# Gated cross-attention with a routed expert layer: setup order, the way to the first expert, place of the gate logits

## The edit

In the setup, group 0's scores alternate with the transposes of group 1, and the queries of group 1 come ahead of the transposes of the third weight. The bias term of group 0's first score tiles is added last instead of first, VectorE computes the bias after the first queries, and the statistics of group 1 come before them. In the bodies, the gate logits come ahead of the second value products on TensorE, and the gate ahead of the second lower context half on VectorE; the accumulator ring follows this order.

In the tail, the last group's x goes to x_in, loaded early, and GpSimd adds the base from there. VectorE normalises the second tile of the last group, copies half of its transposes and writes its last fields. The first W1 split of VectorE and the third W1 load move behind the wait for the scatters. Dummies are added between the gate logits, and those ahead of and between the first expert's transposes are fewer. ScalarE normalises the fourth row block instead of VectorE.

```diff
 TP_USES = [("PT", -1, 0), ("PT", -1, 1), ("PT", -1, 2), ("XT", 1, 0), ("XT", 1, 1),
    ("PT", -1, 3), ("H2T", -2, 0), ("PT", -1, 4), ("H2T", -2, 1)]
-ACC_USES = [("AV", -1, 0), ("Q", 1, 0), ("Q", 1, 1), ("AV", -1, 1), ("GATE", -2, 0), ("O", -1, 0), ("O", -1, 1),
+ACC_USES = [("AV", -1, 0), ("Q", 1, 0), ("Q", 1, 1), ("GATE", -2, 0), ("AV", -1, 1), ("O", -1, 0), ("O", -1, 1),
     ("CUM", -2, 0)]
...
     last, after, _ = tail_bodies(stages)
     last[0]()
-    after[0]()
+    bank, n = ring_use("tp", ((GROUPS - 3) // 2, (GROUPS - 3) % 2), "XT", 1)
+    sp.wait_ge(tp_full[bank], n + 1)
+    sp.dma_start(x_in[0][:, :, :], x_rows[:, (GROUPS - 1) * GT:GROUPS * GT, :]).then_inc(row_loaded[1], 16)
     last[2]()
-    sp.wait_ge(w1_ready, 1)
-    load_w1(sp, 0, 2, 0)
     after[2]()
...
         sp.wait_ge(first_loaded[j], 16)
     sp.wait_ge(xr_loaded[0], 16)
+    sp.wait_ge(w1_ready, 1)
+    load_w1(sp, 0, 2, 0)
     sp.wait_ge(w1_ready, 2)
...
                     pool.wait_ge(tgbo_made, 1)
                 pool.wait_ge(row_loaded[p1], (I[0] + (I[1] - 1) // 2) * 16 + 16)
             r = row[p1][:, t, 0:D]
-            pool.tensor_tensor(r, r, tgbo[:, :], ALU.add).then_inc(row_based, 1)
+            loaded = r
+            if is_fixed(I) and g1 == GROUPS - 1:
+                loaded = x_in[0][:, t, :]
+                if t == 0:
+                    pool.wait_ge(row_scattered[p1], (GROUPS // 2 - 1) * 32)
+                    pool.wait_ge(out_stored[p1], (GROUPS // 2 - 1) * 16)
+            pool.tensor_tensor(r, loaded, tgbo[:, :], ALU.add).then_inc(row_based, 1)
         def count():
...
         base_after(0)
+        base_after(1)
         scale_row()
-        base_after(1)
         scale_after()
         count()
         mix()
         dispatch()
-        *_, fields, send = end
-        fields()
+        *_, send = end
         send()
...
         _, _, _, _, h2T_copy_end, _, _, normalise2, _, gate_exponentials_end = end
         normalise2(0)
-        normalise2(1)
         gate_exponentials()
         h2T_copy_end(0)
-        h2T_copy_end(1)
         split1(1, 16)
         gate_exponentials_end()
...
-        for t in range(GT):
-            for q in range(2):
-                scores_out(t, q)
+        scores_out(0, 0)
         xnT_upper(0)
+        scores_out(0, 1)
+        scores_out(1, 0)
         xnT_upper(1)
+        scores_out(1, 1)
         exponentials(0)
+        q_upper(0)
+        exponentials(1)
+        q_upper(1)
         for c in range(DC):
             weight_copy(2, c)
-        exponentials(1)
-        q_upper(0)
-        q_upper(1)
         for b in range(BATCH):
             values_copy(b)
         normalise_x()
-        act.wait_ge(sides_loaded, 16 * N_SIDES)
-        act.activation(gt[:, :], gin[:, :], ACT.Tanh).then_inc(gates_made, 1)
         for c in range(DC):
             weight_upper(3, c)
         act.wait_ge(consts_made, POOL_CONSTS)
         for r in range(2):
             for part in range(2):
                 values_upper(r, part)
+        act.wait_ge(sides_loaded, 16 * N_SIDES)
+        act.activation(gt[:, :], gin[:, :], ACT.Tanh).then_inc(gates_made, 1)
     head(*head_bodies(stages))
...
     first_upper(1)
     with act.If(n0 > 2):
+        first_rows(3)
         first_upper(2)
...
+        def last_fields():
+
+            g2, p2 = num(I, -2), par(I, -2)
+            dve.wait_ge(top_ready, g2 * 2 + 2)
+            stand_alone(dve)
+            dve.tensor_scalar(row[p2][:, :, C_SCALE], exr[:, :], gt[:, 1:2], None, ALU.mult).then_inc(row_ready, 1)
+            dve.tensor_copy(row[p2][:, :, C_TOK].bitcast(I32), tokf[:, :]).then_inc(row_ready, 2)
+
...
             place()
+
+        def normalise_last():
+
+            g2, p2 = num(I, -2), par(I, -2)
+            dve.wait_ge(scaled2, g2 * 3 + 3)
+            dve.wait_ge(h2T_ready, g2 * 2)
+            dve.tensor_scalar(h2[:, 1, :], row[p2][:, 1, 0:D], row[p2][:, 1, C_RSTD:C_RSTD + 1],
+                              row[p2][:, 1, C_NMR:C_NMR + 1], ALU.mult, ALU.add).then_inc(h2_ready, 1)
+
+        def last_h2T():
+
+            bank, n = ring_use("tp", I, "H2T", 1)
+            dve.wait_ge(tp_full[bank], n + 1)
+            dve.tensor_copy(h2T[:, 2:4, :], tp[bank][:, :].rearrange("p (c k) -> p c k", c=2)).then_inc(h2T_ready, 1)
         def last_slots():
...
         q_lower(1)
+        gate()
         ctx_lower(1)
-        gate()
         sums(1)
         residual(0)
...
-        split1(0, 1)
+        last_h2T()
         cumulative_after()
         slots_after()
-        _, _, _, gate, *_, top, last_slots = end
-        gate()
+        gate_last()
         top()
+        last_fields()
         last_slots()
...
             if m:
                 keys_low(m - 1)
         keys_low(DC - 1)
-        sides()
+        stats_of_x(1, (0, 1))
         q_lower(0)
         q_lower(1)
-        stats_of_x(1, (0, 1))
+        sides()
         _, row_max, _, _, sums, xnT_lower, q_lower, *_ = start
+        xnT_lower(0)
         row_max(0)
+        xnT_lower(1)
         row_max(1)
-        xnT_lower(0)
-        xnT_lower(1)
         sums(0)
         q_lower(0)
         sums(1)
         q_lower(1)
         stats_of_x(2, (1, 0))
         copied(gwT[:, :, :], lambda bank: bank[:, 0:DC * NE].rearrange("p (c e) -> p c e", c=DC), "gw")
-        dve.wait_ge(gates_made, 1)
-        dve.tensor_scalar(tgbo[:, :], tgbo[:, :], gt[:, 0:1], None, ALU.mult).then_inc(tgbo_made, 1)
         for c in range(DC):
             weight_lower(3, c)
         for r in range(2):
             for part in range(2):
                 values_lower(r, part)
+        dve.wait_ge(gates_made, 1)
+        dve.tensor_scalar(tgbo[:, :], tgbo[:, :], gt[:, 0:1], None, ALU.mult).then_inc(tgbo_made, 1)
     head(*head_bodies(stages))
...
     dve.wait_ge(phase_b, 1)
     n0 = blocks_of(dve, 0)
+    split1(0, 1)
     def first_row(j):
...
         dve.tensor_tensor(hBT[0][1][:, :, j * P:(j + 1) * P], oacc[j].rearrange("p (c k) -> p c k", c=DC),
                           hBT[0][0][:, :, j * P:(j + 1) * P].bitcast(F32), ALU.subtract).then_inc(hBT_ready, 1)
+    first_lower(0)
     with dve.If(n0 > 2):
         first_row(2)
-        first_row(3)
-    first_lower(0)
     first_lower(1)
     with dve.If(n0 > 2):
...
             for mm in range(2):
                 m = 2 * q + mm
-                pe.matmul(sc[q][:, mm, 0:QK], ones_r[:, :], bias_parts[:, batch, :],
-                          start=True, stop=False, skip_group_check=True)
+                if not sides_last:
+                    side_values(q, mm, False)
                 last = three(sc[q][:, mm, 0:QK], qT, KB, lambda z: z[:, m, t * P:(t + 1) * P],
-                             lambda z: z[:, batch, m, :], False, True)
-            last.then_inc(sc_full[q], 1)
+                             lambda z: z[:, batch, m, :], sides_last, not sides_last)
+            if not sides_last:
+                last.then_inc(sc_full[q], 1)
+            elif q == 1:
+                pe.wait_ge(sides_made, 1)
+                for first in range(2):
+                    side_values(first, 0, True)
+                    side_values(first, 1, True).then_inc(sc_full[first], 1)
+
+        def side_values(q, mm, last):
+
+            return pe.matmul(sc[q][:, mm, 0:QK], ones_r[:, :], bias_parts[:, batch, :],
+                             start=not last, stop=last, skip_group_check=True)
         def h2_t(j):
...
                                  lambda z: z[:, c, :], c == 0, c == DC - 1)
             last.then_inc(acc_full[bank], 1)
-        def gate_logits():
+        def gate_logits(tiles=range(GT)):
             if not has(I, -2):
                 return
             bank, n = ring_use("acc", I, "GATE", 0)
-            freed("acc", I, "GATE", 0)
-            pe.wait_ge(h2T_ready, num(I, -2) * 2 + 2)
-            for t in range(GT):
+            if tiles[0] == 0:
+                freed("acc", I, "GATE", 0)
+                pe.wait_ge(h2T_ready, num(I, -2) * 2 + 2)
+            for t in tiles:
                 for c in range(DC):
                     last = pe.matmul(acc[bank][:, t * NE:(t + 1) * NE], h2T[:, c, t * P:(t + 1) * P],
                                      gwT[:, c, :], start=(c == 0), stop=(c == DC - 1))
-            last.then_inc(acc_full[bank], 1)
+            if tiles[-1] == GT - 1:
+                last.then_inc(acc_full[bank], 1)
         def project(t):
...
                 ones_by(sums_of[:, 0:NE], run[:, :], True, False)
                 ones_by(sums_of[:, NE:GT * NE], run[:, :], False, False)
-                ones_by(totals, run[:, :], True, False)
                 return
             pe.wait_ge(gate_step, g2 * GATE_STEPS + GATE_STEPS)
             ones_by(sums_of[:, NE:GT * NE], oh[:, 0, :], False, False)
             pe.matmul(sums_of, tri[:, :], oh[:, :, :].rearrange("p t e -> p (t e)"), start=False, stop=True,
                       skip_group_check=True).then_inc(last_counted, 1)
+            ones_by(totals, run[:, :], True, False)
```

(64 more changed lines are left out.)

## The computation

```python
# x: (2, 2048, 512) f32; ctx_1024: (2, 77, 512); 16 heads of 32; 8 experts, 512 -> 2048 -> 512
x = x + tanh(g_xattn) * attention(layernorm(x), ctx_1024, bias + padding mask)   # softmax over 77 keys
h = layernorm(x).reshape(4096, 512)
probs = softmax(h @ gate_w.T + gate_b)
idx, top_prob = argmax(probs), max(probs)              # one expert for each token
pos = place of the token among those of its expert; keep = pos < 640
buf[idx, pos] = h                                      # 8 x 640 x 512
eout = relu(buf @ w1 + b1) @ w2 + b2
x = x + tanh(g_ffn) * eout[idx, pos] * top_prob * keep
```

## Baseline

| what | before |
|---|---|
| median time | 1139.96 us |
| time of the profiled execution | 1149.61 us |
| its span | 1147.9 us |
| TensorE (PE) busy | 1100.8 us, 96% |
| VectorE (DVE) busy | 672.7 us, 59% |
| ScalarE (ACT) busy | 517.5 us, 45% |
| GpSimd (POOL) busy | 320.4 us, 28% |
| mean granted clock of TensorE | 0.974 |
| share of PE in the chain that ended last | 88% |

### Profiler output for the unedited kernel

How to read it: one execution, slowest core, us unless ns; L and a number is a source line. 1 busy time by engine, 2 the same in 40 slices (tenths; PEclk the granted TensorE clock), 3 DMA queues, 4 the chain that set the end, 5 groups by cost and what they waited for, 6 DMA issues and landing times.

```text
span 1147.9 us, 20415 instructions
## 1 busy us (share of the span) xinstructions
PE 1100.8 (96%) x6912; PEld 1004.8 (88%) x6912; DVE 672.7 (59%) x1179; ACT 517.5 (45%) x789; POOL 320.4 (28%) x398
## 2 busy tenths in 40 slices
PE   6899999999999999889999999999999999999996
PEld 6689999999999998788888989998989999998895
DVE  5477777777777776535356743356633363336673
ACT  5465556656565564422334523225423323323551
POOL 5345666666666665420001000010000010001000
PEclk9999999999999999869999999999999999999999
DMA  9841222222222211135226462227342234225640
GB/s 332 299 147 56 74 80 88 73 74 91 70 74 76 91 51 45 45 119 190 88 75 239 150 213 75 76 84 241 131 167 74 75 96 150 75 75 177 218 140 17
DMA packets 66364, 135.18 MB, mean 118 GB/s; under 512 B 4059, under 2 KB 4201, under 8 KB 66213
## 3 DMA queue, kind: packets, MB, share of 16 engines
q1 hardware_dynamic: 61317, 120.31, 30.9%
q0 software_dynamic: 4720, 12.83, 2.9%
q10 hardware_dynamic: 176, 0.07, 0.0%
HBM read 101.42 MB, written 34.49 MB: 118 GB/s over the span
## 4 chain that ended last, share of the span: by engine, by line
PE 88%; DVE 2%; issue 2%; ACT 2%; POOL 1%; DMA 1%; ACTq 0%; POOLq 0%; DVEq 0%; SPq 0%
PE acc L1820 12%; PE sc L1820 12%; PE sc L1822 12%; PE sc L1821 12%; PE acc L1822 12%; PE acc L1821 12%; PE tp L1846 3%; PE sc L1871 1%; PE tp L1820 1%; PE tp L1822 1%; PE tp L1821 1%; PE tp L1886 1%; PE tp L1920 1%; PE sc L1827 1%; PE tp L2113 1%
## 5 line engine op out<-in xcount | busy, mean ns | idle before, releaser
L1165 ACT ACTIVATE hid<-sc,b1T 128x320 f32<-128x320 f32 (+2 forms) x169 | 88.2, 524 | 310.6 <-PE sc L1822 238.0
L872 POOL DMA_INDIRECT out_dram<-xr x27 | 26.9, 998 | 608.2 <-DVE xr L1720 602.6
L1657 DVE CAST hidT1h<-hid 128x256 fp32r<-128x256 f32 (+2 forms) x64 | 24.7, 385 | 139.6 <-ACT hid L1165 133.0
L960 ACT ACTIVATE PTh<-tp 128x512 fp32r<-128x512 f32 x80 | 47.2, 593 | 107.3 <-PE tp L1846 107.3
L720 POOL TENSOR_TENSOR s<-s,rden 128x1232 f32<-128x1232 f32 x32 | 72.0, 2252 | 37.4 <-DVE rden L1426 37.4
L711 POOL TENSOR_TENSOR s<-s,mx 128x1232 f32<-128x1232 f32 x32 | 72.3, 2262 | 34.0 <-DVE mx L1377 33.8
L1820 PE MATMUL acc<-xnTl,WqTh 128*128 128x256 f32 x256 | 74.9, 293 | 1.6 <-DVE xnTl L1434 1.6
L1821 PE MATMUL acc<-xnTh,WqTl 128*128 128x256 f32 x256 | 72.5, 283 | 0.0
L1822 PE MATMUL acc<-xnTh,WqTh 128*128 128x256 f32 x256 | 72.4, 283 | 0.0
L1370 DVE TENSOR_TENSOR PTl<-tp,PTh 128x512 fp32r<-128x512 f32 x80 | 54.4, 689 | 29.2 <-ACT PTh L960 27.7
L1657 DVE CAST hidT0h<-hid 128x256 fp32r<-128x256 f32 (+2 forms) x64 | 24.7, 386 | 74.1 <-ACT hid L1165 74.1
(11 more groups left out here) (292 smaller groups left out, 3634.4 us busy)
## 6 DMA issues: line engine op xcount, KB each, us to landing
raw_w<-in_L_ffn_w_dram SPq DMA_DIRECT2D x64, 1024.0 KB, 6.4
dispatched_rows<-row SPq DMA_DIRECT2D x1, 10320.0 KB, 32.7
xr<-dispatched_rows SPq DMA_DIRECT2D x7, 1290.0 KB, 7.7
x_in<-in_x_dram SPq DMA_DIRECT2D x16, 512.0 KB, 4.6
row<-in_x_dram SPq DMA_DIRECT2D x16, 512.0 KB, 3.8
out_dram<-row SPq DMA_DIRECT2D x16, 512.0 KB, 2.8
raw_w<-in_L_xattn_Wkv_w_dram SPq DMA_DIRECT2D x2, 1024.0 KB, 8.7
b2b<-in_L_ffn_b_dram SPq DMA_DIRECT2D x8, 256.0 KB, 4.5
```

Of the source, the lines that this page charges most:

```text
L872: pool.indirect_dma_start(out_flat, bass.IndirectOffsetOnAxis(ap=xr[odd][:, b, C_TOK:C_TOK + 1].bitcast(I32), axis=0), xr[odd][:, b, 0:D], ...
L960: act.activation(PT[0][:, j, :], tp[bank][:, :], ACT.Copy).then_inc(pt_hi, 1)
L1165: act.activation(dst, up_out(j, k, h, alone), ACT.Relu, bias=b1T[:, bass.ds(col + j, 1)]).then_inc(hid_made, 2 // parts_of(k))
L1657: dve.tensor_copy(hi, hid_of(j, k)).then_inc(hid_hi, 1)
```

## Measured

About level: a run takes 0.39% less time than it did.

The changed kernel takes 1138.05 us, the median of 20 runs (1133.17 to 1142.1); in the same comparison the kernel before takes 1142.93 us, the median of 20 (1138.18 to 1150.32). The ratio is 0.9961 with a 95% interval of 0.9946 to 0.9976: a gain of 4.9 us, where 14.5 were forecast. The profiled execution took 1142.1 us. It is the slowest of the 20: its mean granted clock of 0.981 over 1140.4 us means 21.7 us lost to the low clock, where the mean of the 20 is 15.5.

A forecast was written before the change was run, and what follows sets the result against it. TensorE, busy for 96% of the span, was taken to bound the kernel. Handover 10.5, setup 3 and steady bodies 1 us summed to 14.5 us, so 1125.5 us was predicted, range 1116 to 1134.

The forecast's parts named there:

- the handover from attention to the first expert: Between attention and the first expert: largest place where TensorE idles, runs dummies or is at the lower clock; 10.5 us.
- the setup: Setup: shorter wait for the query halves (about 1.6 us), score-copy wait filled with transposes; about 3 us in sum.
- the steady bodies: Bodies: almost nothing idles, but some low-clock dips may go with the gate matmuls elsewhere; 1 us.
- strongest rival: Bodies: moved gate logits cost about 1 us in each of 14, ending at 1140 us; within 0.5% 0.07, slower 0.03.
- hold 2.4 GHz through both gate groups: Handover: added dummies keep the full clock and halve both gate groups, 3.6 us, half the second staying ahead of the count.
- the rows scattered about 9 us sooner: Handover: with shorter counts and last fields on VectorE, the rows should be scattered about 9 us sooner.
- shorter counts and last fields: Handover: shorter counts, and last fields on VectorE, help the rows scatter about 9 us sooner; no size of their own.
- the last scales: Handover: early load into x_in moves the base additions ahead, so the last scales come about 1.5 us sooner.
- the split normalisation: Handover: normalising the second tile on VectorE saves 0.8 us more.
- the GpSimd copy: Handover: moving the W1 split away takes some 1.8 us off the 2.05 us copy.

## Looking back

### Why the prediction was wrong

The forecast was 14.5 us of gain, from three places: 10.5 in the handover from attention to the first expert, 3 in the setup, 1 in the steady bodies. Measured were 4.9 us (1142.93 to 1138.05 us, ratio 0.9961).

**The main cause is the gate move in the steady bodies, together with a handover that won less than half of its 10.5 us.** The move puts the gate logits, a narrow group of matmuls, ahead of the second value products in every body. The forecast took it as 1 us of gain; it is the one part of the change that made the kernel slower. With only that move undone the changed kernel took 1133.89 us, ratio 0.9899 (0.9867 to 0.9931) to the kernel before: the move costs 4.2 us by the medians and 7.1 by the ratios, about as much as the whole change gains or more. That is 5.2 to 8.1 us short of the forecast; the handover is short by 5.9 to 6.7 us. With the low-clock stretches counted at half their time the move costs 6.4 us, and made alone in the kernel before, 5.5. Counted like this, a body takes 26.6 us with the gate logits behind the second value products and 27.0 with them ahead. Before, the 1.85 us of gate matmuls lay between the second value products and the projection, and covered the way of the context through ScalarE and VectorE; TensorE waited 0.15 us. Ahead of the value products they cover the way of the queries instead: of two accumulator banks the value products now take over the one that holds the second queries, and wait 0.23 us until VectorE has read it. The context's way is covered by only half a projection, 1.4 us, and a gap of 0.22 us inside the projection is left. The step that failed was "In the steady bodies almost nothing idles ... I count 1 us". From idle time near zero it followed only that there was little to win. The forecast also named the other side, as its strongest rival: a wait or a dip of about 1 us in each of 14 bodies. That was the mechanism, and the size is 0.4 us.

**The handover was over-sized.** The forecast had the new dummies, matmuls whose result nobody reads, hold 2.4 GHz through both gate groups, and the rows scattered about 9 us sooner. The terms that it gave a figure make under 8 of these 9; the rest, shorter counts and last fields, had none. In the changed kernel's trace the first group ran at it (16 matmuls in 1.85 us) and the clock fell at 483.0 us, so that the second ran at 1.2 GHz, 1.84 us for each eight. The load of the scattered rows came 4.3 us sooner after the last projection, and the handover became 5.8 us shorter in the traces. By the times it is 4.6 us (0.9939 with the new setup alone, 0.9899 with setup and handover), or 3.8 by the medians. In one profiled execution, of a kernel that differs from the changed one only in the place of one VectorE operation in the bodies, the clock held until 493.0 us; there the rows came 8.0 us sooner and the handover was 9.4 us shorter. So the step that failed is that the dummies keep the clock: they do so in some executions and not in others. With the 12 among the gate logits taken out, or put at the start of the program, 21.9 and 21.2 us were lost to the low clock instead of 15.5, so they do win some of it; in which executions is not on record. The other terms came nearly as said: the last scales 1.1 us earlier against the last projection (5.0 to 3.9 us, where 1.5 were expected), 0.7 us from the split normalisation (1.52 to 0.82, expected 0.8), and the GpSimd copy from 2.05 to 0.19 us. The last five dummies, at half clock, took 2.3 us and kept the final counts waiting 0.9 us past VectorE's result (492.1 to 493.0).

The Trainium skill, page "TensorE: Matmul & The Clock Gate", section "What's actually happening", has activity release the throttle. The trace agrees only in part: from 486 to 496 us TensorE was busy for 10.00 of 10 us and was granted 0.50.

**The setup was under-sized.** The forecast had 3 us. The new setup alone gave 5.9 us by the medians (1143.55 to 1137.67) and 7.0 by the ratio (0.9939, 0.9910 to 0.9967): in the means 1.7 us at full clock, and 3.9 less lost to the low clock, a term that the forecast did not have.

**In sum**, by the means over runs, with each span split into span times mean granted clock (called time at full clock) and the rest (lost to the low clock), the time at full clock rose by 2.9 us (1117.9 to 1120.8: setup -1.7, handover -1.8, gate +6.4) and the time lost to the low clock fell by 8.5 (24.0 to 15.5: setup -3.9, handover -2.4, gate -2.2). Together the setup won 5.6 us, the handover 4.2, and the gate cost 4.2. By this split the net gain of the change is clock; the split of those 8.5 us among the parts is known to 2 or 3 us each. A low-clock stretch in which TensorE waits can cost less than it is counted here, so part of what is put down to the clock in the setup and the handover may be time of the other kind. Why a stretch falls to the low clock in one execution and not in the next stays open. The three runs that the forecast started from also lay low: their median, 1139.96 us, is 3 us under that of 20.

### What to carry to other kernels

Where TensorE's idle time is near zero, ask of each narrow group of matmuls which chain through the other engines it covers: moving it uncovers that chain, and the cost is the chain less what now lies in its place, times the number of bodies. A wait inside a group can be missing from the list of waits; the length of a body, low-clock stretches taken out, shows it. Look also at which accumulator bank the moved group, and each group behind it, takes over. Split each timed span into span times clock and the rest before believing a difference of a few microseconds, and compare the profiled execution's clock with that of the other runs before taking its stretches for typical.

### What the runs showed of the hardware

In the steady bodies the low clock comes in short stretches, which cost up to 1.7 us each; at the handover it lasted 23.9 us in the trace before, and 17.1 in that of the changed kernel. How much is lost differs from run to run: the kernel before had 1134.3 us of span at a mean clock of 0.983 and 1150.9 at 0.971. A profiled execution alone can mislead by more than the change is worth: the two that are compared here lost 29.8 and 21.7 us to the low clock, and the means are 24.0 and 15.5.

Taking the 12 dummies among the gate logits out made the kernel 7.7 us slower by the ratios. Putting 12 at the start of the program, 480 us away, brought 5.9 us of mean span back (1144.7 to 1138.9), but not the clock: 21.9 and 21.2 us were lost to it. In the slow version TensorE stood for 2.3 us within a triple of matmuls at 802.3 to 804.5 us, with nothing awaited; with the 12 at the start it did not. That it was fetching instructions is an inference, and no run isolates it. The Trainium skill, page "Runtime: NRT & Kernel Launch", section "Instruction fetch mechanics", says that instructions are fetched in blocks over a DMA queue of the engine, and that a taken branch to outside the held blocks stalls until the fetch is done; the expert phase branches on the number of blocks, and the DMA view of that kernel from 800 to 806 us has a data queue and an instruction queue at work (packets, MB, share of 16 engines):

```profile
q1 hardware_dynamic: 908, 1.80, 81.8%
q8 instruction: 2, 0.03, 2.3%
```

The first of the two instruction packets began at 801.97 us, 0.3 us before TensorE stopped and 10.6 us after the one ahead of it in that queue; in the changed kernel's trace the packets of that queue between 790 and 804 us are at most 6.6 us apart, and TensorE did not stop there. This fits the inference, and it is one execution of each.
